# Two attention and graph layers: PSUM banks divided three and three, another order on VectorE, low parts on GpSimd

### What is the reference?

```python
# layer 0
h = relu(layernorm(x))
q, k, v = h @ Wq + bq, h @ Wk + bk, h @ Wv + bv          # 8 heads of 64
scores = q @ k.T / 8 + where(adj == 0, -1e9, 0)
x = x + softmax(scores) @ v
# layer 1
h = relu(layernorm(x))
norm_adj = adj * rsqrt(deg)[:, None] * rsqrt(deg)[None, :]
x = x + norm_adj @ (h @ weight) + bias
```

### Which lines change?

Score tiles use three banks and groups three; the group sequence goes round the three by its place in `ORDER`. The bank of a score tile is its number within the batch modulo three, so that tiles 0 and 1 of a batch follow tiles 30 and 31 of the batch before in their banks. In each step VectorE masks the new tile before it turns the last one. The low part of the second layer's rows and the negation of the means go from VectorE to GpSimd.

```diff
-X1_LO = (11, 11, 12, 12)
+X1_LO = (11, 11, 12, 13)
+SCORE_BANKS, GROUP_BANKS = 3, 3
...
 def quarters(first, second, last):
-    run = [("K", 1, 0), ("Q", 1, 0)]
+    had = bank_users("first" if first else "second" if second else "middle")
     flat = []
-    for g in ORDER:
-        there = not (first and g[2] < 0) and not (second and g[2] < -1) and not (last and g[2] > 0)
-        flat += [(g, len(run) % 2, run[-2], c, c == parts(g)[-1]) if there else None for c in parts(g)]
-        if there:
-            run.append(g)
+    for place, g in enumerate(ORDER):
+        bank, here = place % GROUP_BANKS, there(g, first, second, last)
+        flat += [(g, bank, had[bank], c, c == parts(g)[-1]) if here else None for c in parts(g)]
+        if here:
+            had[bank] = g
...
+def score_place(m):
+    return m % GB % SCORE_BANKS
+
+def score_before(m):
+    return max(t for t in range(m - GB, m) if score_place(t) == score_place(m))
...
-        score_bank = [bank(f"score_bank{i}") for i in range(TB)]
-        group_bank = [bank(f"group_bank{i}") for i in range(2)]
+        score_bank = [bank(f"score_bank{i}") for i in range(SCORE_BANKS)]
+        group_bank = [bank(f"group_bank{i}") for i in range(GROUP_BANKS)]
...
-                need(pe, turned, g - 3)
+                need(pe, turned, GB * b + score_before(TB * h + i) + 1)
...
                         n = TB * h + q
-                        if not last or n + 3 < GB:
-                            turn(b, n + 3)
                         if h + 1 < HEADS:
                             mask_scores(b, h + 1, q)
                         elif not last:
                             mask_scores(b + 1, 0, q)
+                        if not last or n + 3 < GB:
+                            turn(b, n + 3)
...
-                nc.vector.tensor_scalar(ln[n]["mv"][:, :, 0], ln[n]["mv"][:, :, 0], -1.0, None, ALU.mult).then_inc(nmean_done[n], 1)
...
+                nc.gpsimd.tensor_scalar(ln[n]["mv"][:, :, 0], ln[n]["mv"][:, :, 0], -1.0, None,
+                                        ALU.mult).then_inc(nmean_done[n], 1)
...
-            def h1_lo_part(b, t):
-                dve.wait_ge(h1_hi, TB * b + t + 1)
-                nc.vector.tensor_tensor(H1[:, LO, :, t], acc[:, t].rearrange("p (c n) -> p c n", n=P),
-                                        H1[:, HI, :, t].bitcast(F32), ALU.subtract).then_inc(h1_done, 1)
+            def h1_lo_part(b, t):
+                pool.wait_ge(h1_hi, TB * b + t + 1)
+                nc.gpsimd.tensor_tensor(H1[:, LO, :, t], acc[:, t].rearrange("p (c n) -> p c n", n=P),
+                                        H1[:, HI, :, t].bitcast(F32), ALU.subtract).then_inc(h1_done, 1)
...
-                    if n == 11 and not last:
+                    for t in range(TB):
+                        if X1_LO[t] == n and not first:
+                            h1_lo_part(b - 1, t)
+                    if n == 12 and not last:
                         rstd(0, b + 1)
```

More of the change, by code:

```diff
@@ L63, with there, bank_users @@
                    + [("A", m, 0) for m in range(TB)] + [("V", 0, 0), ("V", 1, 0), ("K", 1, 0), ("Q", 1, 0)],
-                   (0, 1, 2, 3, 0, 1, 2, 3, 2, 3, 0, 1, 0, 1)))
+                   (0, 1, 3, 4, 0, 1, 3, 4, 3, 4, 2, 0, 1, 2)))
 AFTER = tuple(zip([("L", n, -2) for n in range(TB)] + [("G", i, -1) for i in range(CB)]
-                  + [("L", n, -1) for n in range(TB)], (0, 1, 0, 1, 2, 3, 2, 3, 0, 1, 2, 3)))
-AFTER_HAD = ((0, ("G", 2, -2)), (1, ("G", 3, -2)))
+                  + [("L", n, -1) for n in range(TB)], (0, 1, 2, 0, 3, 4, 3, 4, 1, 2, 0, 1)))
+AFTER_HAD = ((0, ("G", 1, -2)), (1, ("G", 2, -2)), (2, ("G", 3, -2)))
 def parts(group):
     return (None,) if group[0] in "XA" else tuple(range(4))
+SCORE_BANKS, GROUP_BANKS = 3, 3
+def there(group, first, second, last):
+    return not (first and group[2] < 0) and not (second and group[2] < -1) and not (last and group[2] > 0)
+def bank_users(kind):
+    had = {bank: group for group, bank in BEFORE}
+    if kind == "first":
+        return had
+    for n, k in enumerate((("first", True, False), ("second", False, True), ("middle", False, False))):
+        if kind == k[0]:
+            break
+        for place, g in enumerate(ORDER):
+            if there(g, k[1], k[2], False):
+                had[place % GROUP_BANKS] = g
+        had = {bank: (g[0], g[1], g[2] - 1) for bank, g in had.items()}
+    return had
 def quarters(first, second, last):
-    run = [("K", 1, 0), ("Q", 1, 0)]
+    had = bank_users("first" if first else "second" if second else "middle")
     flat = []
-    for g in ORDER:
-        there = not (first and g[2] < 0) and not (second and g[2] < -1) and not (last and g[2] > 0)
-        flat += [(g, len(run) % 2, run[-2], c, c == parts(g)[-1]) if there else None for c in parts(g)]
-        if there:
-            run.append(g)
+    for place, g in enumerate(ORDER):
+        bank, here = place % GROUP_BANKS, there(g, first, second, last)
+        flat += [(g, bank, had[bank], c, c == parts(g)[-1]) if here else None for c in parts(g)]
+        if here:
+            had[bank] = g
     assert len(flat) == sum(PARTS) and len(PARTS) == HEADS * TB
@@ L373, in scores @@
                     pe.wait_ge(k_doubled[pair % 2], 32 * (PAIRS // 2 * b + pair // 2 + 1))
-                need(pe, turned, g - 3)
+                need(pe, turned, GB * b + score_before(TB * h + i) + 1)
                 for s in (HI, LO):
-                    mm = nc.tensor.matmul(score_bank[i][:], QS[:, pair % 2, h % 2, P * i:P * i + P],
+                    mm = nc.tensor.matmul(score_bank[score_place(TB * h + i)][:], QS[:, pair % 2, h % 2, P * i:P * i + P],
                                           KS[:, pair % 2, h % 2, s], start=(s == HI), stop=(s == LO))
@@ L501, in exponent @@
                 act.wait_ge(masked, g + 1)
-                nc.scalar.activation(score_bank[i][:], score_bank[i][:], ACT.Exp, scale=-1.0,
+                scores = score_bank[score_place(TB * h + i)]
+                nc.scalar.activation(scores[:], scores[:], ACT.Exp, scale=-1.0,
                                      bias=nmin[:, h, i:i + 1], accum_out=sums[:, h, i:i + 1]).then_inc(exp_done, 1)
@@ L652, in mask_scores @@
                 nc.vector.sem_inc(dve_gate, 1)
-                nc.vector.tensor_tensor_reduce(score_bank[i][:], score_bank[i][:], mask[:, i], 1.0, 3.4e38,
+                scores = score_bank[score_place(TB * h + i)]
+                nc.vector.tensor_tensor_reduce(scores[:], scores[:], mask[:, i], 1.0, 3.4e38,
                                                ALU.add, ALU.min, nmin[:, h, i:i + 1]).then_inc(masked, 1)
@@ L662, in turn @@
                 to = blocks[:, k % 2].rearrange("p (b j i r) -> p b j i r", b=4, j=TB, i=2)
-                nc.vector.transpose(to[:, :, :, i % 2], score_bank[i][:].rearrange(
+                nc.vector.transpose(to[:, :, :, i % 2], score_bank[score_place(m)][:].rearrange(
                     "p (j c b) -> p b j c", j=TB, b=4)).then_inc(turned, 1)
@@ L742, in ln_x1 @@
                             ln_moments(1, b)
-                    if X1_LO[t] == n:
-                        h1_lo_part(b, t)
             def ln_x(b, n):
@@ L793, in _ @@
             mask_scores(0, 0, 2)
+            turn(0, 0)
             mask_scores(0, 0, 3)
-            turn(0, 0)
             turn(0, 1)
@@ L816, in _ @@
             ln_moments(1, BATCH - 1)
-            for t in range(TB):
-                h1_lo_part(BATCH - 1, t)
             for part in after[4 * TB:]:
@@ L827, in rstd @@
                 nc.gpsimd.tensor_tensor(ln[n]["rstd"][:], ln[n]["var"][:], half[:], ALU.pow).then_inc(rstd_done[n], 1)
+                nc.gpsimd.tensor_scalar(ln[n]["mv"][:, :, 0], ln[n]["mv"][:, :, 0], -1.0, None,
+                                        ALU.mult).then_inc(nmean_done[n], 1)
+                pool.wait_ge(rstd_done[n], b + 1)
                 pool.wait_ge(nmean_done[n], b + 1)
-                pool.wait_ge(rstd_done[n], b + 1)
                 nc.gpsimd.tensor_tensor(ln[n]["var"][:], ln[n]["mv"][:, :, 0], ln[n]["rstd"][:],
@@ L901, in _ @@
             rstd(1, BATCH - 1)
+            for t in range(TB):
+                h1_lo_part(BATCH - 1, t)
 _INS = ['x', 'adj', 'L0_gnn_Wq', 'L0_gnn_bq', 'L0_gnn_Wk', 'L0_gnn_bk', 'L0_gnn_Wv', 'L0_gnn_bv',
```

### What does the profiler show before the change?

How to read it: one execution, slowest core, us unless ns; L and a number is a source line. 1 busy time by engine, 2 the same in 40 slices (tenths; PEclk the granted TensorE clock), 3 DMA queues, 4 the chain that set the end, 5 groups by cost and what they waited for, 6 DMA issues and landing times.

```text
span 3483.1 us, 58014 instructions
## 1 busy us (share of the span) xinstructions
PE 3062.8 (88%) x16400; PEld 2576.0 (74%) x16400; DVE 2744.3 (79%) x5394; ACT 2248.1 (65%) x4113; POOL 1782.7 (51%) x1031
## 2 busy tenths in 40 slices
PE   6788899898999888998888998988998889988896
PEld 4677777777777777777777877777777777777775
DVE  6688887788877788877788877888877888778873
ACT  5666666666666666666666666666666666666662
POOL 1455555555555555555555555555545555545553
PEclk8899999999999999999999999999999999999998
DMA  5666666666666666666666666666666666666662
GB/s 188 192 195 212 215 209 213 196 209 211 216 203 207 198 212 217 211 206 201 206 211 210 212 206 197 210 214 212 207 205 201 211 212 218 204 199 208 211 201 101
DMA packets 423860, 710.96 MB, mean 204 GB/s; under 512 B 27792, under 2 KB 289936, under 8 KB 423824
## 3 DMA queue, kind: packets, MB, share of 16 engines
q1 hardware_dynamic: 423824, 710.52, 64.0%
HBM read 341.32 MB, written 301.99 MB: 185 GB/s over the span
## 4 chain that ended last, share of the span: by engine, by line
issue 50%; POOL 29%; DVE 13%; PE 3%; ACT 2%; DMA 2%; POOLq 1%; DVEq 0%; SPq 0%; ACTq 0%
POOL PTLO L858 20%; POOL acc L838 4%; POOL acc L846 3%; DVE score_bank L653 2%; DVE stats L688 2%; DVE mv L697 2%; DVE blocks L663 2%; PE group_bank L320 2%; DVE KS L631 2%; DMA exchange<-blocks 2%; DVE QS L631 1%; POOL rstd L827 1%; DVE mv L695 1%; ACT score_bank L502 1%; DVE osum L671 1%
## 5 line engine op out<-in xcount | busy, mean ns | idle before, releaser
L858 POOL TENSOR_TENSOR PTLO<-PTLO,PTHI 128x1024 fp32r<-128x1024 f32 x512 | 1223.5, 2390 | 1465.1 <-ACT PTHI L509 1465.1
L502 ACT ACTIVATE score_bank<-score_bank,nmin 128x512 f32<-128x512 f32 x1024 | 677.4, 662 | 1047.9 <-DVE nmin L653 1039.7
L663 DVE STREAM_TRANSPOSE blocks<-score_bank 128x512 f32<-128x512 f32 x1024 | 729.8, 713 | 239.2 <-ACT score_bank L502 228.2
L653 DVE CUSTOM_DVE_ANT_0 score_bank<-score_bank,mask 128x512 f32<-128x512 f32 x1024 | 693.2, 677 | 47.6 <-PE score_bank L376 36.8
L376 PE MATMUL score_bank<-KS,QS 128*128 128x512 f32 x2048 | 680.5, 415 | 43.7 <-DMA KS<-KS 21.9
L400 PE MATMUL o_bank<-PTHI,VS 128*128 128x256 f32 x2048 | 562.6, 296 | 61.9 <-POOL PTLO L858 61.7
L320 PE MATMUL group_bank<-AT,H 128*128 128x512 f32 x1488 | 431.5, 428 | 157.5 <-DVE KS L631 69.3
L509 ACT CAST PTHI<-PTLO 128x1024 fp32r<-128x1024 f32 x512 | 536.0, 1047 | 46.1 <-PE o_bank L400 19.8
L400 PE MATMUL o_bank<-PTLO,VS 128*128 128x256 f32 x2048 | 549.0, 289 | 0.0
L320 PEld LDWEIGHTS group_bank<-AT,H 128*128 128x128 f32 x1488 | 291.4, 203 | 266.6 <-DVE H L641 90.4
L400 PEld LDWEIGHTS o_bank<-PTHI,VS 128*128 128x128 f32 x2048 | 403.4, 197 | 106.6 <-POOL PTLO L858 60.2
(11 more groups left out here) (72 smaller groups left out, 3482.8 us busy)
## 6 DMA issues: line engine op xcount, KB each, us to landing
exchange<-blocks SPq DMA_DIRECT2D x512, 512.0 KB, 3.4
PTLO<-exchange SPq DMA_DIRECT2D x512, 512.0 KB, 4.3
KS<-KS SPq DMA_DIRECT2D x256, 256.0 KB, 6.0
hn<-in_x_dram SPq DMA_DIRECT2D x128, 256.0 KB, 4.9
acc<-in_x_dram SPq DMA_DIRECT2D x128, 256.0 KB, 3.9
out_dram<-res SPq DMA_DIRECT2D x128, 256.0 KB, 4.5
blocks<-in_L_gnn_Wk_dram SPq DMA_DIRECT2D x1, 1024.0 KB, 7.8
res<-in_L_gnn_Wq_dram SPq DMA_DIRECT2D x1, 1024.0 KB, 10.4
```

The lines of the kernel that those rows point to most:

```text
L502: nc.scalar.activation(score_bank[i][:], score_bank[i][:], ACT.Exp, scale=-1.0, bias=nmin[:, h, i:i + 1], accum_out=sums[:, h, i:i + 1]).t ...
L653: nc.vector.tensor_tensor_reduce(score_bank[i][:], score_bank[i][:], mask[:, i], 1.0, 3.4e38, ALU.add, ALU.min, nmin[:, h, i:i + 1]).then_ ...
L663: nc.vector.transpose(to[:, :, :, i % 2], score_bank[i][:].rearrange("p (j c b) -> p b j c", j=TB, b=4)).then_inc(turned, 1)
L858: nc.gpsimd.tensor_tensor(PTLO[:, k % 4], PTLO[:, k % 4].bitcast(F32), PTHI[:, k % 2].rearrange("p m q r -> p q m r").bitcast(F32), ALU.su ...
```

### How fast was the old version?

| | before |
|---|---|
| time, median of 3 runs | 3487.35 us (3486.91 to 3489.6) |
| profiled execution | 3484.86 us, span 3483.1 us |
| TensorE matmul busy | 3062.8 us (88%) |
| VectorE busy | 2744.3 us (79%) |
| ScalarE busy | 2248.1 us (65%) |
| GpSimd busy | 1782.7 us (51%) |
| mean granted clock of TensorE | 0.958 |

### What happened to the run time?

Change in run time: +0.74%.

The changed kernel takes 3512.97 us (median of 4 runs, 3511.68 to 3521.98) against 3488.47 us of the kernel before on the same chip: ratio 1.0074, 95% interval 1.0058 to 1.009. It is slower by 24.5 us. The profiled execution has a span of 3511.9 us and a mean granted clock of 0.948 (0.958 before).

A forecast was written before the change was run, and what follows sets the result against it. TensorE was taken to set the pace (88% busy), idling mostly for group banks. Per batch 6.4 (banks) + 1.0 (clock) - 3.4 (score banks) = 4.0 us, times 32 some 128 us: 3360 us, range 3230 to 3480.

The forecast's parts named there:

- The waits for group banks: TensorE's waits for VectorE to empty a bank: 8.5 us a batch, three quarters (6.4 us) to go with three group banks.
- That these 6.4 us are won at the end: In the sum per batch, the 6.4 us of removed TensorE waits for group banks counted in full as time gained.
- GpSimd "has room" for the low parts: Four low parts of H, 3.8 us per batch on VectorE, go to GpSimd; off TensorE's path, but shortens VectorE's lag.
- The price of three score banks: Score tiles wait for banks: 1.5 us each for two tiles at a batch's start, 0.4 for the rest; 3.4 a batch.
- VectorE's lag: A score tile was masked as late as 5.9 us after its matmul began; relieving VectorE was to shorten this.
- The clock: Mean granted clock, 0.958 before, might rise with fewer waits: an estimated 1 us more gained per batch.
- The way to slower: Lag stays 5.9 us, TensorE waits at most score tiles, 13 us a batch; about 3630 us; slower overall given 0.16.

### Why was the prediction wrong?

The forecast was 3360 us, a gain of 4 us a batch; the kernel took 3513 us. The main cause of the measured outcome is twofold, and each part was shown by a run. First, the low parts of H moved to GpSimd stand in its program ahead of a short computation that ScalarE needs to normalise the next batch's rows (`rstd`, from the rows' variance), and ScalarE stalls for it, 144 us over the span; with `rstd` computed ahead of the low parts, and nothing else altered, the changed kernel took 3454 us, 1% less than before. This is what made it slower. Second, what the change won in waits for group banks was held back at SyncE: before a pair of heads can be scored, its K must be copied to the other half of the partitions, and SyncE issues these copies only behind its wait for the landing of a store. With only the copies moved ahead of that wait the changed kernel took 3320 us. The same move in the kernel before gave 12 us (3476). With both moves the changed kernel took 3272 us.

- **The waits for group banks** (the PSUM banks of the linear products), of which three quarters were to go: right. They fell from 272.1 to 76.6 us, 72%, or 6.1 us a batch against 6.4 forecast.
- **That these 6.4 us are won at the end**: this step failed. It took a wait of TensorE that disappears for time that disappears. The first score tile of a batch needs the copies of K, and they hang on a chain that does not pass through the group banks: the transpose of a masked tile on VectorE, its store, the landing, SyncE's next instruction, copy. At the start of one batch in the changed kernel K was ready 9.5 us before that tile and the copies were issued 2.4 us later; TensorE came early and waited (81.0 us over the span, before 21.9). The trace of the kernel before already held the sign: by its landing times, the first score tile of a batch started within 0.6 us of the landing of its copies in 31 of 32 batches, and the tile in the middle of a batch that needs new copies within 0.2 us in 29. TensorE waited little for them there, and with the copies moved ahead it won only 12 us, since its waits for group banks stayed (274.1 us). With the copies out of that queue the change was worth 156 us against 128 forecast, but 204 us (3476 to 3272) without ScalarE's stall, so that the nearness to 128 is in part luck.
- **GpSimd "has room" for the low parts**: failed as a step, though its sum was right. GpSimd is busy 56% of the span. But it works in order, and the work behind the new instructions was urgent: the diff puts `rstd` one step later, behind three low parts of H and one of P, so that 1.5 us of small operations came some 8 us later than they could have, and ScalarE lost 4.5 us in a batch.
- **The price of three score banks**, 3.4 us a batch in waits for banks that VectorE's transposes free: these waits rose from 5.7 to 106.2 us, 3.1 us a batch, so the size was right, but by luck. With ScalarE's stall removed they were 48.5 us, 1.3 us a batch above those before; with both moves 35.4 us. VectorE's lag shrank as forecast: from the start of a score tile's matmul to the start of its mask it was 3.6 us before and 1.8 us after (medians over all tiles).
- **The clock**, 1 us a batch from fewer waits: wrong in sign. The mean granted clock fell from 0.958 to 0.948 in the profiled executions; over all runs it was 0.949 to 0.958 for the kernel before and 0.948 to 0.952 for the changed one. TensorE's waits had become fewer and longer in places (up to 5.1 us for K, before up to 2.1); that this lowered the clock was not tested. With the copies of K ahead of the load it was 0.962, and TensorE's busy time fell from 3062 to 2998 us with the same instructions.
- **The way to slower** that was named, a VectorE that stays late, did not come about: its masks wait 324.5 us for TensorE, nine times as long as before (36.8 us).

TensorE's waits for the low parts of P (the softmax weights, from GpSimd) grew from 61.7 to 113.0 us and stayed near 100 us in the fastest run, most of it at one step of each batch (step 10: 95 of the 113 us). That TensorE simply arrives there earlier, while the normalisation of the second layer's rows, which stands ahead in GpSimd's program, takes as long as before, is read from the trace and was not tested.

The Trainium skill, in "Perfetto Trace Analysis", section "Optimizing Scalar/DVE Operations", says that moving work between VectorE and GpSimd might not help, since the two share an SBUF read port. Here it helped: with `rstd` ahead of the low parts, the kernel took 3454 us with the low parts of H and the negation of the means on GpSimd, and 3484 us with them on VectorE.

### What carries over to other kernels?

Before counting a removed wait as won, follow the next instruction that bounds a whole round of the loop, here the first score tile of a batch, through every queue that it depends on, the one that issues the transfers too; a transfer that is ready but stands behind a wait for another transfer's landing is a limit that no busy share shows. When work moves to an engine with idle time, look at what stands directly behind it in that engine's program and who waits for that. Two limits one behind the other each look nearly worthless when removed alone: 12 us for the queue, and 34 us for the changed banks, order and engines with ScalarE's stall removed, but 217 us for both (3488 to 3272).

### What did the runs show of the hardware?

The copies of K took a median of 6.0 us to land when they were issued right behind the load of the turned blocks, and 4.0 us when they were issued ahead of it (4.5 us with `rstd` earlier as well), though at the start of a batch the load followed 0.1 us behind their issue.

A low part of H, 128x512, took 1291 ns on GpSimd against 993 ns on VectorE, over the whole span. The 993 ns is a mean of two cases. In the kernel before it took VectorE 680 ns (median) in the 97 cases with no GpSimd operation beside it, and 1971 ns in the 31 that began while one ran. The negation of a 128x4 tile on VectorE took 170 ns in the 32 cases with GpSimd idle, and 2214 ns in the 32 that began while it worked (medians), as in this one:

```profile
1885.19 2.39 POOL L858 TENSOR_TENSOR PTLO<-PTLO,PTHI 128x1024 fp32r<-128x1024 f32 x1
1885.40 2.21 DVE L697 TENSOR_SCALAR mv<-mv 128x4 f32<-128x4 f32 x1
```

Each of those 32 negations ended 23 to 32 ns after the GpSimd operation beside it. Masks of score tiles in PSUM took 669 ns (median) with or without a GpSimd operation running. So the mean of 1144 ns for the negation was mostly waiting; after the change the 128x4 addition that followed it took 350 ns on average, against 160 before.
